# Attention scores for the row maximum: two heads on the two row halves of TensorE, gathered once per group

### What is the reference?

```python
def attn(hidden_states, Wq, Wk, Wv, Wo):        # H=16 heads, HKV=4, D=64, causal
    q, k, v = ...                               # projections
    q = _apply_rope(q, cos, sin)
    k = _apply_rope(k, cos, sin)
    scores = jnp.einsum('bkgqd,bkpd->bkgqp', qg, k) * scale
    scores = jnp.where(causal, scores, jnp.float32(-1e+30))
    probs = jax.nn.softmax(scores, axis=-1)
    out = jnp.einsum('bkgqp,bkpd->bkgqd', probs, v)
    return out @ Wo

x = x + 0.5 * ffn(_layernorm(x))                # ffn: silu(gate) * up, then down; HIDDEN=768
x = x + attn(_layernorm(x), Wq, Wk, Wv, Wo)
x = x + 0.5 * ffn(_layernorm(x))                # x: (2, 2048, 256) float32
```

### What was edited?

The staging tile now holds, for the first head of each pair, the rounded part in columns 0 to 63 and the rest in 64 to 127, and for the second head the other way round. After the transpose the rounded queries of an even head lie on rows 0 to 63 and those of an odd head on rows 64 to 127; the rounded keys are on both. Step S now multiplies only these 64 rows, and the steps of two heads for the same chunk follow each other directly. All pairs of a group, and the D steps, move behind the last ST step of the group and ahead of the PV steps. Before, step S multiplied all 128 rows, so the rest of the queries was part of the score that the maximum is taken of.

```diff
--- before.py
+++ after.py
@@ -82,9 +82,9 @@
         timed = []
 
         def scores(u, lo, hi):
-            todo = [(h, c) for h in range(heads) for c in range(self.chunks(u))]
-            for i, (h, c) in enumerate(todo):
-                timed.append((lo + (hi - lo) * i / len(todo), ("S", u, h, c)))
+            todo = [(pair, c) for pair in range(heads // 2) for c in range(self.chunks(u))]
+            for i, (pair, c) in enumerate(todo):
+                timed.append((lo + (hi - lo) * i / len(todo), ("S2", u, pair, c)))
             timed.append((lo + (hi - lo) * (len(todo) - 0.5) / len(todo), ("D", u)))
 
         def tile(t, proj, part, turn):
@@ -127,12 +127,15 @@
                 top = GROUP * (g + 1) if g < groups else 1e9
                 mine = [s for at, s in timed if GROUP * g <= at < top and s[0] != "SUM" and g < groups]
                 sums = [s for at, s in timed if GROUP * g <= at < top and s[0] == "SUM"]
+                pairs = [s for s in mine if s[0] in ("S2", "D")]
+                mine = [s for s in mine if s[0] not in ("S2", "D")]
                 n = min(GROUP, end - GROUP * g)
                 for i in range(n):
                     self.steps.append(("ST", GROUP * g + i))
                     if GROUP * g + i >= 2:
                         self.steps.append(("ACC", GROUP * g + i - 2))
                     self.steps += mine[len(mine) * i // n:len(mine) * (i + 1) // n]
+                self.steps += pairs
                 if n <= 0:
                     self.steps += [("ACC", i) for i in range(end - 2, end)] + [s for at, s in timed if end <= at < end + 1]
                 if g >= 1:
@@ -157,6 +160,8 @@
                 self.steps[at:at] = [("LN", 2)]
             self.steps.append(("Y", tiles - 1))
 
+        self.steps = [one for s in self.steps for one in
+                      ([("S", s[1], 2 * s[2] + a, s[3]) for a in range(2)] if s[0] == "S2" else [s])]
         projected = [s[1] for s in self.steps if s[0] == "PROJ"]
         self.tile_no = {t: i for i, t in enumerate(projected)}
         self.ring = [s for s in self.steps if s[0] in ("PROJ", "S", "Q", "K", "ST", "SUM", "Y")]
@@ -368,6 +373,16 @@
         def res_tile(first, n):
             return res[:, bass.ds(first * D, n * D)]
 
+        def rounded_part(st):
+
+            flat = st[:, 0:G, :].rearrange("p (j a) (b d) -> p j (a b) d", a=2, b=2)
+            return flat[:, :, 0:4:3, :]
+
+        def rest_part(st):
+
+            flat = st[:, 0:G, :].rearrange("p (j a) (b d) -> p j (a b) d", a=2, b=2)
+            return flat[:, :, 1:3, :]
+
         def cast_weights(copy, i):
 
             at = slice(i * HC * D, (i + 1) * HC * D)
@@ -488,8 +503,8 @@
                         pool.wait_ge(stage_hi, count("tile2", 2 * plan.tile_no[t] + 2))
                         rot = rotated[:, t % ROT_SLOTS, :].rearrange("p (h d) -> p h d", d=DH)
                         st = stage[:, t % STAGE_SLOTS, :, :]
-                        nc.gpsimd.tensor_tensor(st[:, 0:G, DH:P], rot[:, 0:G, :], st[:, 0:G, 0:DH].bitcast(F32),
-                                                ALU.subtract).then_inc(stage_lo, 1)
+                        nc.gpsimd.tensor_tensor(rest_part(st), rot[:, 0:G, :].rearrange("p (j a) d -> p j a d", a=2),
+                                                rounded_part(st).bitcast(F32), ALU.subtract).then_inc(stage_lo, 1)
                         for half in range(2):
                             nc.gpsimd.tensor_tensor(st[:, G + 1, half * DH:(half + 1) * DH], rot[:, G, :],
                                                     st[:, G, 0:DH].bitcast(F32), ALU.subtract).then_inc(stage_lo, 1)
@@ -590,8 +605,9 @@
                         rot = rotated[:, t % ROT_SLOTS, :].rearrange("p (h d) -> p h d", d=DH)
                         act.wait_ge(rot_ready, count("tile", i + 1))
                         act.wait_ge(ring_ready, count("ring", plan.ready_no["K", plan.slot_mate(t)] if i >= STAGE_SLOTS else 0))
-                        nc.scalar.copy(stage[:, t % STAGE_SLOTS, 0:G + 1, 0:DH], rot).then_inc(stage_hi, 1)
-                        nc.scalar.copy(stage[:, t % STAGE_SLOTS, G, DH:P], rot[:, G, :]).then_inc(stage_hi, 1)
+                        nc.scalar.copy(rounded_part(stage[:, t % STAGE_SLOTS]), rot[:, 0:G, :].rearrange("p (j a) d -> p j a d", a=2)).then_inc(stage_hi, 1)
+                        nc.scalar.copy(stage[:, t % STAGE_SLOTS, G, :].rearrange("p (a d) -> p a d", a=2),
+                                       rot[:, G:G + 1, :].broadcast_to([P, 2, DH])).then_inc(stage_hi, 1)
                     elif s[0] == "K":
                         t = s[1]
                         act.wait_ge(ring_ready, count("ring", plan.ready_no[s]))
@@ -959,10 +975,12 @@
                             pe.wait_ge(ring_emptied["act"], count("act", plan.emptied[key][1] if key in plan.emptied and (u < S_AHEAD or u >= AHEAD) else 0))
                         w = plan.width(u, c)
                         k0, n = plan.first(u, c) * P, max(w, 2 * P)
-                        mb = take_ring_bank(s)
-                        last = nc.tensor.matmul(mb[:, 0:n], queries[:, h, u * P:(u + 1) * P], keys[:, 0, k0:k0 + n],
-                                                start=True, stop=True)
-                        last.then_inc(ring_ready, 1)
+                        if h % 2 == 0:
+                            pair = [take_ring_bank(("S", u, h + a, c)) for a in range(2)]
+                            for a in range(2):
+                                rows = slice(a * DH, (a + 1) * DH)
+                                nc.tensor.matmul(pair[a][:, 0:n], queries[rows, h + a, u * P:(u + 1) * P],
+                                                 keys[rows, 0, k0:k0 + n], start=True, stop=True).then_inc(ring_ready, 1)
                     elif s[0] == "ST":
 
                         i = s[1]
```

### Where does the old version spend its time?

How to read it: one execution, slowest core, us unless ns; L and a number is a source line. 1 busy time by engine, 2 the same in 40 slices (tenths; PEclk the granted TensorE clock), 3 DMA queues, 4 the chain that set the end, 5 groups by cost and what they waited for, 6 DMA issues and landing times.

```text
span 2537.9 us, 50244 instructions
## 1 busy us (share of the span) xinstructions
PE 2385.4 (94%) x12980; PEld 1696.7 (67%) x13092; DVE 1484.9 (59%) x3418; ACT 1040.4 (41%) x2131; POOL 1695.4 (67%) x1619
## 2 busy tenths in 40 slices
PE   7889998999899999999987999989998999999998
PEld 6667665766566666666866666657665766666667
DVE  5576645665466646664555665456645666466544
ACT  4334443443434444443433444434343444434433
POOL 5547785677667776776434577847785777667763
PEclk9999998999899999999999999989998999999989
DMA  4000000000000000000100000000000000000001
GB/s 129 0 1 2 1 1 2 1 1 2 2 1 2 1 1 1 1 1 1 50 18 1 1 1 2 1 2 1 1 1 2 2 1 1 1 1 1 1 1 33
DMA packets 11670, 17.86 MB, mean 7 GB/s; under 512 B 496, under 2 KB 10224, under 8 KB 11376
## 3 DMA queue, kind: packets, MB, share of 16 engines
q1 hardware_dynamic: 8448, 8.39, 1.0%
q0 software_dynamic: 1088, 3.67, 0.6%
q10 hardware_dynamic: 1840, 2.36, 0.3%
HBM read 10.22 MB, written 4.19 MB: 6 GB/s over the span
## 4 chain that ended last, share of the span: by engine, by line
PE 72%; issue 14%; POOL 7%; DVE 5%; DVEq 1%; ACT 0%; POOLq 0%; ACTq 0%
PE bank L990 18%; PE bank L975 17%; PE bank L973 11%; PE bank L963 9%; PE bank L938 6%; PE bank L1010 5%; POOL split L465 4%; PE bank L1002 2%; PE bank L949 2%; DVE attnT L797 2%; POOL work L508 1%; DVE recipT L788 1%; DVE recipT L792 1%; PE bank L876 0%; DVE bank L769 0%
## 5 line engine op out<-in xcount | busy, mean ns | idle before, releaser
L508 POOL TENSOR_TENSOR work<-work 128x512 f32<-128x512 f32 x960 | 1257.0, 1312 | 142.8 <-PE bank L1002 55.0
L622 ACT ACTIVATE work<-bank 128x512 f32<-128x512 f32 x1088 | 650.1, 599 | 854.2 <-PE bank L975 408.2
L975 PE MATMUL bank<-split 128*128 128x512 f32 x2176 | 684.4, 396 | 0.0
L766 DVE TENSOR_REDUCE chunk_max<-bank 128x1 f32<-128x512 f32 (+1 forms) x768 | 479.2, 641 | 257.7 <-PE bank L963 253.7
L990 PE MATMUL bank<-work,values 128*64 128x256 f32 x4352 | 529.2, 385 | 0.3 <-ACT work L622 0.3
L973 PE MATMUL bank<-diag,ones_r 128*128 128x512 f32 x1088 | 492.6, 453 | 37.0 <-ACT values L582 12.5
L963 PE MATMUL bank<-split 128*128 128x512 f32 (+2 forms) x1280 | 456.6, 402 | 4.8 <-DVE chunk_max L769 4.6
L975 PEld LDWEIGHTS bank<-split 128*128 128x128 f32 x2176 | 412.6, 190 | 70.2
L990 PEld LDWEIGHTS bank<-work,values 128*64 128x64 f32 x4352 | 287.9, 136 | 198.5 <-issue 54.1
L484 POOL TENSOR_TENSOR rotated<-rope_a,rope_b 128x320 f32<-128x320 f32 x128 | 111.5, 871 | 368.2 <-DVE rope_b L756 367.9
L769 DVE CUSTOM_DVE_ANT_0 bank<-bank,causal 128x384 f32<-128x384 f32 (+3 forms) x512 | 283.6, 563 | 119.3 <-PE bank L963 111.0
(11 more groups left out here) (77 smaller groups left out, 2163.7 us busy)
## 6 DMA issues: line engine op xcount, KB each, us to landing
res<-in_L_attn_hidden_states SPq DMA_DIRECT2D x8, 512.0 KB, 3.7
out<-res SPq DMA_DIRECT2D x8, 512.0 KB, 2.9
wqkv<-in_L_attn_Wq POOLq DMA_DIRECT2D x2, 512.0 KB, 8.8
wout<-in_L_attn_Wo POOLq DMA_DIRECT2D x4, 256.0 KB, 11.1
work<-in_L_ffn_w_gate ACTq DMA_DIRECT2D x1, 768.0 KB, 4.9
work<-in_L_ffn_w_up ACTq DMA_DIRECT2D x1, 768.0 KB, 7.9
work<-in_L_ffn_w_down ACTq DMA_DIRECT2D x1, 768.0 KB, 11.8
cos_t<-rope_cos POOLq DMA_DIRECT2D x1, 512.0 KB, 13.8
```

The lines of the kernel that those rows point to most:

```text
L508: nc.gpsimd.tensor_tensor(row_acc[:, u % 2, :], probsT[:, i % P_SLOTS, :], other, ALU.add).then_inc(added, 1)
L622: nc.scalar.activation(probsT[:, i % P_SLOTS, :], ring_bank[plan.bank(s)][:, :], ACT.Exp).then_inc(exp_done, 1)
L766: nc.vector.tensor_reduce(cell, src, AX_X, ALU.max).then_inc(ring_emptied["dve"], 1)
L975: last = nc.tensor.matmul(sb_, keys[:, part, j * P:(j + 1) * P], queries[:, :, u * P:(u + 1) * P], start=False, stop=(part == 1 and j < u))
```

### What were the times without the change?

| | |
|---|---|
| time, median of 3 runs | 2541.98 us (2539.23 to 2543.37) |
| time of the profiled execution, and its span | 2539.77 us, 2537.9 us |
| TensorE (PE) busy | 2385.4 us, 94% |
| weight loads (PEld) busy | 1696.7 us, 67% |
| VectorE (DVE) busy | 1484.9 us, 59% |
| ScalarE (ACT) busy | 1040.4 us, 41% |
| GpSimd (POOL) busy | 1695.4 us, 67% |

### What happened to the run time?

New time over old: 1.0248, so slower.

The changed kernel takes 2602.84 us (2599.6 to 2611.84), the kernel before 2540.97 us beside it: a ratio of 1.0248, 95% interval 1.0221 to 1.0276. It is 62 us slower, where 66 us less was forecast.

A forecast was written before the change was run, and what follows sets the result against it. TensorE was taken to bound the attention passes. Pairing saves 131 us, less 12 for loads and imperfect overlap, 41 for shape switches and 12 for new waits: 66 us less than 2541.98, so 2476 us, range 2430 to 2550.

The forecast's parts named there:

- TensorE bounds the attention passes: In the attention passes, TensorE was busy 147.38 and 148.78 of 150 us in two stretches, above VectorE, ScalarE and GpSimd.
- Row halves overlap as the value matmuls' column halves do: At the 1280 score matmuls for the maximum, 262 us: perfect pairing saves 131 us, less 12 for weight loads and imperfect overlap.
- Saving on the scores less the changes of shape: On TensorE: 131 us from pairing, less 12 for weight loads and imperfect overlap, less 41 for switches of array shape.
- A change of shape costs 0.15 us per group: Each of 272 groups gains a switch of array shape on TensorE, at 0.15 us each, 41 us.
- Gathering keeps the changes of shape few: With a group's scores gathered, each of 272 groups was to gain one switch of array shape, 41 us.
- New waits, 12 us: VectorE gets four to six scores at once, exact scores come closer together: waits for ring banks and divided sums, 12 us.
- The strongest way to the other side: Row halves of the score matmuls do not overlap, leaving only switches and waits, about 2595 us; slower was given 0.14.

### Why was the prediction wrong?

The prediction was 2476 us with a range of 2430 to 2550; measured were 2602.84, slower by 2.5% against a forecast of 2.6% faster. The main cause of the outcome is that gathering the scores gives VectorE four to eight maxima in one burst, ahead of the divided sums in its program order. TensorE then waits for those sums at the output projection. That wait rose from 14.8 to 78.3 us, all idle time of TensorE from 152.5 to 245.1 us, and this swallowed what the row halves saved. With the output projection moved behind the value matmuls, and nothing else, the kernel took 2513.53 us, 89 us less and 1% faster than before the change; with VectorE's maxima halved in width it took 2518.63 us. The late sums are not all of the miss: the kernel before gains 13.5 us by the same move, and with the projection late in both kernels the change gains 12.5 us, where 66 were forecast. The overlap saved about half of what was put down for it, and the other new waits came to more than twice the 12 us.

The times side by side:

| | projection where it was | projection behind the value matmuls |
|---|---|---|
| full height, spread (before) | 2538.67 to 2540.97 us | 2525.99 us |
| row halves, spread | 2592.56 us | not run |
| full height, gathered | 2599.48 us | 2562.88 us |
| row halves, gathered (the change) | 2602.84 us | 2513.53 us |

Step by step:

- TensorE bounds the attention passes: right for the kernel before, 147 to 149 of 150 us busy in two stretches. It was then taken to hold for the new order. It did not: in the same stretches TensorE was busy for 137 us. Its share of busy time is that of one order of work, and the change altered the order.
- Row halves overlap as the value matmuls' column halves do, so that pairing saves 131 us less 12 for weight loads and imperfect overlap: right that they overlap, wrong in size. Both matmuls of a pair start within 3 ns. But four value matmuls take 0.45 us against 0.86 for four full-width ones, while a pair of 512 columns takes 0.34 us against 0.46 for two full-height scores, one of 384 columns 0.28 against 0.35, and one of 256 columns 0.22 against 0.23. Weighted by their shares, that is an estimate of some 60 us over 640 pairs, against 119 in the sum. The Trainium skill, "TensorE: Matmul & The Clock Gate", Part 3 on packing small matmuls, says that matmuls on different row groups run at the same time; this trace agrees, with the 3 ns.
- Saving on the scores less the changes of shape, 131 - 12 - 41 = 78 us against the kernel before: too high. With the projection late in both kernels TensorE's busy time fell from 2370.8 to 2332.2 us, 39 us less, or 48 with the time at the lower clock (65.6 and 75.4 us lost) taken out. Against gathered scores at full height the halves do better, 2403.3 to 2332.2 us busy and 2562.88 to 2513.53 us in time, but gathering itself had first cost that kernel 32.5 us of busy time.
- A change of shape costs 0.15 us per group: too high, and read from rows that hold something else. The mean of 0.24 us and "nothing extra" came from three scores taken to be of 512 columns, 0.72 us at 709.66 us of the kernel before. The rows merge different widths, and the middle one has 384 columns, as the same instructions show by their forms (here the first two of the three):

```profile
L963 PE MATMUL bank<-split x2: 333/361/389, 709.7 to 709.9; 128*128 128x512 f32 x1, 128*128 128x384 f32 x1
```

  By single records they take 0.23, 0.17 and 0.33 us, and the last holds a change of shape of 0.09 us. The other row, two scores of 384 columns in 0.63 us ahead of the value matmuls, is a slow case: the median of such twos is 0.44 us. Into the first pair of a group the changed kernel takes the same 0.09 us more (326 ns instead of 232).
- Gathering keeps the changes of shape few: right, and more needed than was forecast. The same pairs spread among full-height matmuls took 2592.56 us, 54 us more than before: a lone pair of 384 columns cost 0.58 us against 0.36 for two full-height scores. TensorE let the full-height matmul behind the pair start only 0.37 us after it, where a single score of 384 columns gave way after 0.18, and the next one followed after 0.34 us instead of 0.22. The Trainium skill, "TensorEngine Tiling (Array Packing)", Tiling Modes, Key Properties, says that changing the tiling mode drains TensorE; the starts of the spread pairs fit that, with these numbers.
- New waits, 12 us: this is the step that failed, and the one that turned a gain into a loss. The idle time grew by 93 us. The groups hand VectorE four, six or eight scores at once, where the kernel before had one to four. The prediction set VectorE's 0.56 to 0.64 us per score against 1.8 us of value matmuls and looked at ring banks, but did not follow VectorE's queue to what stands behind the maxima. At 543.40 us TensorE multiplied the row sums; VectorE was in the diagonal (1.24 us) and then four maxima (2.21 us), and needed 2.9 us more for the chain of transposes, reciprocal and product. TensorE had two exact scores to pass and stood for 2.96 us. In the kernel before, VectorE had been idle for 1.10 us when the sums came. Even with the projection moved, the change has 29 us more idle time (152.6 to 181.4); ahead of the scores 22.7 us are waits for ScalarE to copy the values out of a bank of the ring, where the kernel before waited 12.5 us for that ahead of its exact scores.
- What the wait drew behind it was not in the sum at all. Twice in each pass the wait was about 2.96 us, 16 times and 47 us in all. After eight of them the granted clock fell to its lower level, 1.2 GHz, for a stretch: after the one that ended at 548.77 it was 0.51 over 550 to 553 us, where 535 to 545 had 1.00, and 0.50 after the one at 825.28. After seven others it did not, as at 575.04, and in the last one, which ended at 2414.64, it fell 1 us before the wait was over. By the mean granted clock, 0.972 over 2537.9 us before and 0.965 over 2600.7 after, the loss to the lower level went from 71.1 to 91.0 us, 20 more, which stands in the busy time and hides part of what the halves saved; the nine stretches are 34 us long together, so about 17 of the 20. At full height in the gathered order, where this wait was at most 1.9 us, the mean clock was 0.976.
- The strongest way to the other side was named as "the halves do not overlap", about 2595 us. The time came close to it by another way: the halves did overlap. At full height in the gathered order the kernel took 2599.48 us, so that gathering alone, with no change in the scores' height, makes a loss of the same size.

The rows of the granted clock in the changed kernel (stretch, length, PE, PEld, DVE, ACT, POOL, clock):

```profile
535.00:545.00 10.00, 9.35 (x55) 5.82 (x52) 5.89 (x13) 2.99 (x6) 6.82 (x6) 1.00 0.01 2
550.00:553.00 3.00, 3.00 (x10) 1.73 (x8) 0.47 (x2) 1.17 (x3) 0.00 (x0) 0.51 0.01 3
576.00:579.00 3.00, 3.00 (x19) 1.87 (x19) 1.41 (x3) 1.69 (x4) 0.09 (x1) 1.00 0.00 0
826.50:829.50 3.00, 3.00 (x10) 1.76 (x8) 0.45 (x2) 1.14 (x3) 0.00 (x0) 0.50 0.03 8
```

What stays open: gathering at full height still costs 37 us with the late projection in both (2562.88 against 2525.99 us), of which 32.5 us are TensorE's busy time (2403.3 against 2370.8). Six gathered full-height scores, two of 512 columns and four of 384, took 1.74 us, where two times 0.23, four times 0.175 and a change of shape of 0.09 make 1.25. The trace shows one wait for a bank of the ring in them (the fifth score's weight load stood 0.34 us for ScalarE's exponential); how much of the 32.5 us is of this kind, no run separates. What slows a pair to 0.34 us is open as well.

### What carries over to other kernels?

When steps are gathered to spare TensorE changes of shape, follow the consuming engine's queue in program order, through the burst, to the next result that TensorE itself waits for, and move that result's use back by as much as the burst puts in front of it. A saving on the bounding engine counts only as far as its idle time stays; compare busy time and idle time apart, since here 30 us less busy came with 93 us more idle. Two overlapping half-height matmuls pay in a row of several pairs, not one by one between full-height matmuls, and even in a row a pair took 0.34 us where 0.23 would be half of two full-height ones. Before a price is read from a merged row, look at the shapes it merges.

### What did the runs show of the hardware that was not expected?

- A lone pair of half-height matmuls costs on both sides. In the records of single matmuls in the spread order, the median from an exact score's last matmul to a pair was 326 ns instead of 232, from a pair of 512 columns to the diagonal matmul 421 ns instead of 231, and from that to the next 338 instead of 236. From one pair of 512 columns to the next in the gathered order it was 337 ns from start to start, where perfect overlap would give the 231 ns of a single full-height score. The page "TensorE: Matmul & The Clock Gate" of the Trainium skill, Part 3, says that a weight load overlaps a matmul in flight only when the row group differs. The traces do not agree: at full height the load for the next score starts 3 ns after the score before it (709.660 and 709.663 us, a matmul's record of 389 ns), on the same rows, and in the changed kernel the loads for a second pair start 107 ns after the first pair (1036.226 and 1036.333 us), also on the same rows and while its matmuls run. The later start of the loads goes with the 100 ns more between pairs; no run shows that it causes them.
- VectorE's diagonal product of 128x512 took 0.69 us at the median before, and 0.93 in the changed kernel, with single ones up to 1.79 us, at the same shape. In the changed kernel all 78 products of the diagonal over 0.8 us, and all 56 of the divided sums over 0.6 us (1.48 us at 547.24, median 0.47), overlap an addition of GpSimd's row sums, where of the faster ones 22 of 50 and 30 of 72 do. In the kernel before it is 35 of 41 and 62 of 62 slow ones. The rows of the changed kernel:

```profile
L797 DVE TENSOR_TENSOR diag<-ident_r,neg_max x128: 691/928/1794, 130.9 to 2479.4; 128x512 fp32r<-128x512 f32 x128
L813 DVE TENSOR_TENSOR attnT<-attn_raw,recipT x128: 424/472/1504, 157.0 to 2511.8; 128x256 f32<-128x256 f32 x128
...
545.84 2.60 POOL L523 TENSOR_TENSOR work<-work 128x512 f32<-128x512 f32 x2 [0.87 <-ACT work L638]
```

The Trainium skill, "SBUF — State Buffer", Terms, says that VectorE and GpSimd share a pair of ports as an exclusive lock. The overlap at 547.24 us fits, but no run took GpSimd's work away, so it is not shown here.
